# Expert tiles of 128 rows in place of 256 in a routed feed-forward stage

## The edit

A tile has 128 rows (`TT = 1`), so there are 71 tiles instead of 39. A chunk of the first product is now 128 partitions by 128 rows, and four chunks share a bank where two did. A tile's eight chunks make two groups of four (`CG`, `NJ`) instead of four groups of two, and two tiles in flight have their own banks and their own `h_f`, so the waits on a bank look two tiles back and not one. The table scratch `tab_3` moves into an area that is free by then.

```diff
-TT = 2
+TT = 1
+CG = 4
+NJ = KF // CG
 TR = TT * P
 TILES = NTOK // TR + E - 1
-        h_f = area(KF // 2, 2 * TR)
+        h_f = area(2, NJ, CG * TR)
 # ScalarE
-                for j in range(KF // 2):
-                    after(act, sig["hs_ready"], (k - 1) * (KF // 2) + j + 1 if not isinstance(k, int) or k else 0)
-                    act.wait_ge(sig["h_done"], k * (KF // 2) + j + 1)
-                    for c in (2 * j, 2 * j + 1):
-                        last = sc.activation(h_f[:, j, (c % 2) * TR:(c % 2 + 1) * TR], bank[1 + j][:, (c % 2) * TR:(c % 2 + 1) * TR], ACT.Relu,
+                for j in range(NJ):
+                    after(act, sig["hs_ready"], (k - 2) * NJ + j + 1 if not isinstance(k, int) or k > 1 else 0)
+                    act.wait_ge(sig["h_done"], k * NJ + j + 1)
+                    for c in range(CG * j, CG * (j + 1)):
+                        at = slice((c % CG) * TR, (c % CG + 1) * TR)
+                        last = sc.activation(h_f[:, u, j, at], bank[1 + 2 * u + j][:, at], ACT.Relu,
 # VectorE
-                for j in range(KF // 2):
-                    hi = h_hi[:, u, 2 * j:2 * j + 2, :].rearrange("p c t -> p (c t)")
+                for j in range(NJ):
+                    hi = h_hi[:, u, CG * j:CG * (j + 1), :].rearrange("p c t -> p (c t)")
-                    ve.tensor_copy(hi, h_f[:, j, :]).then_inc(sig["h_hi_ready"], 1)
+                    ve.tensor_copy(hi, h_f[:, u, j, :]).then_inc(sig["h_hi_ready"], 1)
 # TensorE, first product
-                if not isinstance(k, int) or k:
-                    pe.wait_ge(sig["h_ready"], (k - 1) * (KF // 2) + j + 1)
-                for c in (2 * j, 2 * j + 1):
-                    to = bank[1 + j][:, (c % 2) * TR:(c % 2 + 1) * TR]
+                if not isinstance(k, int) or k > 1:
+                    pe.wait_ge(sig["h_ready"], (k - 2) * NJ + j + 1)
+                for c in range(CG * j, CG * (j + 1)):
+                    to = bank[1 + 2 * u + j][:, (c % CG) * TR:(c % CG + 1) * TR]
 # TensorE, second product
-                for c in (2 * j, 2 * j + 1):
+                for c in range(CG * j, CG * (j + 1)):
```

More of the change, by code:

```diff
@@ L161, in build @@
         left = sb("left", [P, B * S + 4], U8)
-        tab_f = sb("tab_f", [1, 6, TILES + 1])
-        tab_3 = sb("tab_3", [1, 2, (TILES + 1), E])
+        tab_f = sb("tab_f", [1, 3, TILES + 1])
         tab_i = sb("tab_i", [1, 2 * (TILES + 1) + E], I32)
@@ L242, in build @@
         slot = area(SETS, GT, dt=I32)
+        tab_3 = Area(work)(2, TILES + 1, E, parts=1)
         area = Area(work)
@@ L688, in relu @@
                 k = i * PER + q
+                u = q % 2
                 e = act.value_load(tab_i[0:1, bass.ds(k, 1)], min_val=0, max_val=E - 1)
-                for j in range(KF // 2):
-                    after(act, sig["hs_ready"], (k - 1) * (KF // 2) + j + 1 if not isinstance(k, int) or k else 0)
-                    act.wait_ge(sig["h_done"], k * (KF // 2) + j + 1)
-                    for c in (2 * j, 2 * j + 1):
-                        last = sc.activation(h_f[:, j, (c % 2) * TR:(c % 2 + 1) * TR], bank[1 + j][:, (c % 2) * TR:(c % 2 + 1) * TR], ACT.Relu,
+                for j in range(NJ):
[4 more added lines that the diff above has]
+                        last = sc.activation(h_f[:, u, j, at], bank[1 + 2 * u + j][:, at], ACT.Relu,
                                              bias=b1_s[:, bass.ds(e * KF + c, 1)], scale=relu_scale[:, bass.ds(e, 1)])
@@ L1085, in split_x @@
                 k, u = i * PER + q, q % 2
-                after(dve, sig["h_done"], (k - 1) * (KF // 2))
+                after(dve, sig["h_done"], (k - 1) * NJ)
                 dve.wait_ge(sig["xg_ready"], k + 1)
@@ L1094, in split_h @@
                 after(dve, sig["y_done"], k - 1)
-                for j in range(KF // 2):
-                    n = k * (KF // 2) + j + 1
-                    hi = h_hi[:, u, 2 * j:2 * j + 2, :].rearrange("p c t -> p (c t)")
-                    lo = h_lo[:, u, 2 * j:2 * j + 2, :].rearrange("p c t -> p (c t)")
+                for j in range(NJ):
+                    n = k * NJ + j + 1
+                    hi = h_hi[:, u, CG * j:CG * (j + 1), :].rearrange("p c t -> p (c t)")
+                    lo = h_lo[:, u, CG * j:CG * (j + 1), :].rearrange("p c t -> p (c t)")
                     dve.wait_ge(sig["h_ready"], n)
-                    ve.tensor_copy(hi, h_f[:, j, :]).then_inc(sig["h_hi_ready"], 1)
+                    ve.tensor_copy(hi, h_f[:, u, j, :]).then_inc(sig["h_hi_ready"], 1)
                     dve.wait_ge(sig["h_hi_ready"], n)
-                    ve.tensor_tensor(lo, h_f[:, j, :], hi, ALU.subtract).then_inc(sig["hs_ready"], 1)
+                    ve.tensor_tensor(lo, h_f[:, u, j, :], hi, ALU.subtract).then_inc(sig["hs_ready"], 1)
             def finish(i, q):
@@ L1263, in second_product @@
                     after(pe, sig["y_read"], k - 1)
-                pe.wait_ge(sig["hs_ready"], k * (KF // 2) + j + 1)
-                for c in (2 * j, 2 * j + 1):
+                pe.wait_ge(sig["hs_ready"], k * NJ + j + 1)
+                for c in range(CG * j, CG * (j + 1)):
                     hi = w2_h[:, bass.ds(e * (2 * WSLOT) + c * D, D)]
@@ L1273, in second_product @@
                         last = te.matmul(to, h_lo[:, u, c, ts], hi, start=False, stop=(c == KF - 1 and t == TT - 1))
-                if j == KF // 2 - 1:
+                if j == NJ - 1:
                     last.then_inc(sig["y_done"], 1)
```

## The computation

```python
x = x + align(ctx, layernorm(x))            # pairwise distances, DTW cost, backtrack, scatter-add
xt = layernorm(x)
probs = softmax(xt @ Wr + br); gate = max(probs); idx = argmax(probs)      # E = 8 experts
xn = layernorm(xt) * ln_g + ln_b
h = relu(xn @ W1[idx] + b1[idx])            # D = 256 -> F = 1024
x = x + gate * (h @ W2[idx] + b2[idx])      # F = 1024 -> D = 256
```

## Where the time went without the edit

| | |
|---|---|
| time, median of 3 (lowest to highest) | 977.0 us (975.55 to 977.24) |
| span of the profiled execution | 975.5 us |
| PE busy over the span | 607.9 us (62%) |
| DVE busy | 742.2 us (76%) |
| ACT busy | 440.5 us (45%) |
| POOL busy | 328.8 us (34%) |
| first expert tile's load issued; last expert matmul ends | 526.8 us; 961.7 us |

### Profiler output for the unedited kernel

How to read it: one execution, slowest core, us unless ns; L and a number is a source line. 1 busy time by engine, 2 the same in 40 slices (tenths; PEclk the granted TensorE clock), 3 DMA queues, 4 the chain that set the end, 5 groups by cost and what they waited for, 6 DMA issues and landing times.

```text
span 975.5 us, 18738 instructions
## 1 busy us (share of the span) xinstructions
PE 607.9 (62%) x4878; PEld 535.9 (55%) x4879; DVE 742.2 (76%) x1929; ACT 440.5 (45%) x980; POOL 328.8 (34%) x292
## 2 busy tenths in 40 slices
PE   3777730000000000679921999999999999999994
PEld 3666630000000000568821889988888899889983
DVE  5999979997799779789971667776777667766762
ACT  3988853501502344765420544444444444444440
POOL 2466640000338904377773011221112111221122
PEclk9999975555555555555555999999999999999997
DMA  4654515333551810415666011111111111111100
GB/s 140 198 188 155 195 45 186 85 85 80 149 150 43 241 58 0 143 34 185 203 212 205 12 31 54 45 49 49 54 43 35 49 54 43 44 57 48 42 12 1
DMA packets 70688, 90.28 MB, mean 93 GB/s; under 512 B 6658, under 2 KB 63303, under 8 KB 70504
## 3 DMA queue, kind: packets, MB, share of 16 engines
q1 hardware_dynamic: 58520, 61.14, 22.0%
q0 software_dynamic: 6816, 16.92, 5.0%
q10 hardware_dynamic: 5296, 11.54, 3.5%
HBM read 61.43 MB, written 29.97 MB: 94 GB/s over the span
## 4 chain that ended last, share of the span: by engine, by line
PE 45%; DVE 8%; POOL 7%; issue 4%; ACT 1%; DMA 1%; DVEq 0%; POOLq 0%; SPq 0%; ACTq 0%
PE bank L1254 7%; PE bank L1256 7%; PE bank L1255 7%; PE bank L1273 7%; PE bank L1271 7%; PE bank L1272 7%; POOL sorted_rows L509 7%; DVE work L914 5%; PE bank L1238 2%; PE bank L1202 1%; DVE work L933 1%; DVE w_mem L893 0%; ACT w_mem L613 0%; DVEq L914 0%; POOL w_mem L498 0%
## 5 line engine op out<-in xcount | busy, mean ns | idle before, releaser
L694 ACT ACTIVATE work<-bank,b_s,relu_scale 128x256 f32<-128x256 f32 x312 | 159.1, 560 | 203.3 <-PE bank L1256 201.7
L518 POOL DMA_INDIRECT out<-work x78 | 86.8, 1113 | 355.5 <-DVE work L1117 343.4
L1254 PE MATMUL bank<-work,w_mem 128*128 128x256 f16 x624 | 171.3, 275 | 1.1 <-DVE work L1090 1.1
L1255 PE MATMUL bank<-work,w_mem 128*128 128x256 f16 x624 | 171.3, 275 | 0.0
L1256 PE MATMUL bank<-work,w_mem 128*128 128x256 f16 x624 | 171.3, 274 | 0.0
L1271 PE MATMUL bank<-w_mem 128*128 x624 | 170.1, 273 | 0.0
L1272 PE MATMUL bank<-w_mem 128*128 x624 | 170.1, 273 | 0.0
L1273 PE MATMUL bank<-w_mem 128*128 x624 | 170.1, 273 | 0.0
L1100 DVE CAST w_mem<-work 128x512 f16<-128x512 f32 x156 | 66.4, 425 | 117.2 <-ACT work L694 115.7
L1185 PE MATMUL bank<-ssq,ones_f 128*128 128x8 f32 x4 | 1.2, 372 | 218.5 <-ACT w_mem L598 175.3
L1185 PEld LDWEIGHTS bank<-ssq,ones_f 128*128 128x128 f32 x4 | 1.0, 310 | 218.8 <-ACT w_mem L598 175.4
(11 more groups left out here) (196 smaller groups left out, 1396.9 us busy)
## 6 DMA issues: line engine op xcount, KB each, us to landing
w_mem<-in_L_ffn_W ACTq DMA_DIRECT2D x11, 1024.0 KB, 6.4
work<-sorted_rows SPq DMA_DIRECT2D x39, 260.0 KB, 2.8
w_mem<-in_x SPq DMA_DIRECT2D x32, 256.0 KB, 3.0
work<-in_x SPq DMA_DIRECT2D x6, 1024.0 KB, 6.6
w_mem<-in_L_ffn_W SPq DMA_DIRECT2D x5, 1024.0 KB, 10.9
w_mem<-in_ctx SPq DMA_DIRECT2D x32, 77.0 KB
dist_rows<-w_mem SPq DMA_DIRECT2D x32, 77.0 KB
w_mem<-dist_rows SPq DMA_DIRECT2D x11, 224.0 KB, 3.7
```

Source lines behind the costliest of these rows:

```text
L518: gp.indirect_dma_start(out_rows, bass.IndirectOffsetOnAxis(ap=tile_in[:, q, t, C_ID:C_ID + 1].bitcast(I32), axis=0), y_o[:, q % OUTS, t, ...
L694: last = sc.activation(h_f[:, j, (c % 2) * TR:(c % 2 + 1) * TR], bank[1 + j][:, (c % 2) * TR:(c % 2 + 1) * TR], ACT.Relu, bias=b1_s[:, bas ...
L1254: te.matmul(to, hi, x_hi[:, u, d, :], start=(d == 0), stop=False)
L1255: te.matmul(to, hi, x_lo[:, u, d, :], start=False, stop=False)
```

## Expected

The prediction took TensorE to bound the expert-tile stage: 5.5 us a tile, 392 us for 71 tiles instead of 426 us for 39, so 34 us less. It gave 943 us, between 932 and 1,030, with chance 0.68 of faster.

## Timing with the edit

New time over old: 1.148, so slower.

The changed kernel takes 1,121.92 us (median of 4 runs, 1,119.92 to 1,125.41) where the kernel before took 976.56 us beside it: a ratio of 1.148, 95% interval 1.146 to 1.151. It is 145 us slower.

A forecast was written before the change was run, and what follows sets the result against it.

The forecast's parts named there:

- its sum for the array: Expert-tile stage on TensorE: 2.7 + 2.6 + 0.2 = 5.5 us a tile, 392 us for 71 tiles against 426 us for 39.
- TensorE bounds the stage before: Expert-tile stage before the change: TensorE busy all 320 us, 0.109 us a matmul; VectorE has work for 225, ScalarE for 147.
- The first product's matmul falls to about 0.056 us, and a tile to 5.5 us: First product: 128 moving columns instead of 256 take a matmul from 0.109 to about 0.056 us, a tile from 10.9 to 5.5.
- Every weight load hides behind a matmul half as long: TensorE weight loads: records of 0.10 us overlap, so loads can follow each other every 0.04 us, as in the routing.
- The other engines must keep a step of 5.5 us: VectorE, at 2.2 us for splits plus about 2 us other work, and ScalarE both fit each tile's step; VectorE has smaller slack.
- The prediction's own bound for ScalarE: ScalarE in each tile: its ten instructions cost less than 0.56 us each, so it was said to fit the 5.5 us step.
- The strongest way to a slower kernel: First product: load's 0.10 us not hidden under 0.056 us; tile 7.5 us, kernel 1,085 us; chance of any slower result 0.30.
- Its price with the load half hidden, 1,025 us: Milder case of the unhidden weight load in the first product: the kernel takes about 1,025 us.

## Review

### Why the prediction was wrong

The prediction was 943 us, between 932 and 1,030; measured were 1,121.9 us. The main cause is TensorE's instruction stream: each tile computes 48 weight addresses in registers and loads two experts' numbers, whatever its rows, and with almost twice as many tiles (71 for 39) that stream needs 8.1 us a tile where the matmuls need 5.5. With one expert's weights at constant addresses and no register loads on TensorE, and the same weight loads, matmuls and waits, the changed kernel took 942.1 us. That the forecast's 943 us is met so closely there says that its sum for the array was right; the changed kernel is not bound by the array.

- **TensorE bounds the stage before: right.** It had no idle time at 0.109 us a matmul. With constant addresses and no register loads, the kernel with 256-row tiles kept its time (ratio 0.9986, interval 0.9968 to 1.0005), so its stream was hidden.
- **The first product's matmul falls to about 0.056 us, and a tile to 5.5 us: right for the matmuls, wrong for the tile.** With constant addresses a matmul of 128 columns followed the last every 0.055 us and a tile took 5.5 us. In the changed kernel three such matmuls took 0.26 us in place of 0.167, and a tile began with a pause of 1 us. The sum of 392 us for 71 tiles took TensorE for its array alone; measured were 576 us.
- **Every weight load hides behind a matmul half as long: right.** With constant addresses the loads came every 0.055 us and TensorE was busy for 300 of 300 us. In the changed kernel itself they came at that pace for a short stretch behind a group of the second product, while the stream was ahead.
- **"The other engines must keep a step of 5.5 us": this step failed, for it went through VectorE and ScalarE and left out TensorE's own queue.** The two engines do keep it: with constant addresses VectorE had work for 220 and ScalarE for 203 of 300 us, 4.0 and 3.7 us a tile. (The prediction's own bound for ScalarE, ten instructions of under 0.56 us, left room for 5.6 us, so it did not show the fit.) What was left out, and so put at nothing, is what is paid for each tile and each weight address, not for each row. The change halves the rows of a tile and leaves this as it is, and the trace of the kernel before already had it: a register operation of 46 ns for each address in TensorE's queue, and a load of 302 ns for each expert's number. In the changed kernel it made a tile 8.1 us.
- **The strongest way to a slower kernel was taken to be the weight load of 0.10 us: wrong cause.** Its price, 1,085 us, lies nearer to the measured time than the forecast does, but that is luck: with constant addresses the same loads hide. (Its price with the load half hidden, 1,025 us, does not follow from its own terms; halfway between 943 and 1,085 is 1,014 us.)

How the 180 us between 942 and 1,122 us divide was tried by doing each part alone. The arithmetic of the addresses, with the expert's number from a counter in a register, made 1,044.5 us: 102 us, or 1.4 us a tile, with the counter's three register operations a tile in it. The register loads alone, with constant addresses, made 942.2 us; by the stage of the tiles, 399.9 us as against 394.2 us without them, they cost about 6 us, and an earlier start of the stage hid that in the time. Both together cost 180 us, so on top of the arithmetic the loads add 77 us, or up to a quarter more if the counter's operations cost what they take in the queue (an estimate: three with records of some 0.04 us and 0.06 us between them, 0.3 us a tile, 21 us in all). From the start of the first load to the end of what belongs to the second, TensorE's queue is taken for 1.26 us (the median of the changed kernel's trace; 0.9 us of it are the two loads and the operation of 0.15 us behind each). A stream that runs ahead hides nearly all of that; one that is already late shows most of it, as the pause of about 1 us in each tile.

One page of the Trainium skill bears on this. "TensorE: Matmul & The Clock Gate", section "Back-to-back issue gap", gives about 81 ns for each pair of weight load and matmul of 128 columns in a sustained stream, and N / 2.4 + 2.5 ns, 56 ns here, as the gap of an isolated one. The changed kernel's 0.26 us for three, 87 ns each, looks like the first figure. It is not the pair's own limit in this case: with constant addresses the same pairs of load and matmul ran at 0.055 us in the first products of the whole stage, and there the measurement decides.

The 0.12 us from the load before a computed address to the load behind it divide so in the changed kernel's trace (medians from 600 to 1,100 us): 0.03 us until the register operation starts, 0.046 us for its record, and 0.05 us from its end to the start of the load. What stays open is whether these last 0.05 us are a wait for the operation's result. The queue's other instructions, register operations and register loads among them, also follow each other at 0.06 us from end to start, and no run separates the two.

### What to carry to other kernels

TensorE had two limits here, the work of its array and the instructions that feed it, and the smaller tiles divided the first and repeated the second. Before halving a tile, count what is paid for each tile and each address (register operations, loads of an index, waits) in the engine's own queue, and hold it against the new step, not the old one. Where "issue" ends the idle time and loads with a reused address follow at once while those with a new one lag, make the addresses constant in one run: it prices the stream in one number, here 180 us. Compare the stage itself and not the whole time alone, where a few microseconds of another stage can hide a cost of the same size.

### What the runs showed of the hardware that had not been expected

- Where the stream was behind the matmuls, a new weight address computed in a register spaced TensorE's loads by 0.12 us, a reused one by 0.01 us; with constant addresses the spacing was 0.055 us, the matmul's own.
- A register load from SBUF took 302 ns in TensorE's queue, and what it cost hung on whether the stream was ahead of the matmuls or behind them: two a tile added about 6 us to the stage where addresses were constant (394.2 to 399.9 us), and 77 us to the time where they were computed (1,044.5 to 1,121.9 us).
- TensorE's matmul busy time does not show a starved stream here. In the run with the arithmetic alone the matmul records cover 298 of 300 us, as in the run with constants they cover 300, yet 3,178 matmuls were recorded against 4,029. The busy time of the weight loads does show it: 245 us against 285 us.
